# A five-layer tower on one core: weight products first, the sort at its step's end, tiles asked for ahead of a barrier, and a norm turned unsplit

**Trace summary.** The page is one execution under the profiler, slowest core; times in us unless marked ns, Lnnn a source line. Parts: engine busy times, 40 slices in busy tenths (PEclk is TensorE's granted clock), DMA queues, the critical chain, the costliest instruction groups (busy, mean ns, idle before and its releaser), DMA issues. The chain is left out here.

```text
span 1090.6 us, 24923 instructions
## 1 busy us (share of the span) xinstructions
PE 995.2 (91%) x7474; PEld 899.9 (83%) x7475; DVE 619.1 (57%) x1652; ACT 594.5 (55%) x2079; POOL 268.1 (25%) x487
## 2 busy tenths in 40 slices
PE   4989999448999999499999999999999999769998
PEld 3778988448999998488888888888888988549997
DVE  2434666613111111377777777777777776576675
ACT  1324444223434343277777777777777777565562
POOL 6522455617000000356321212122121211100000
PEclk9999999859999999699999999999999999879999
DMA  7459300171111110012000000000000000000001
GB/s 183 112 187 313 96 29 28 53 202 33 41 42 41 40 40 26 18 34 56 16 2 1 0 0 0 0 0 0 0 0 0 0 1 2 1 1 30 26 26 37
DMA packets 37373, 46.70 MB, mean 43 GB/s; under 512 B 5220, under 2 KB 33086, under 8 KB 36546
## 3 DMA queue, kind: packets, MB, share of 16 engines
q1 hardware_dynamic: 24722, 30.76, 9.4%
q0 software_dynamic: 4608, 9.44, 3.2%
q10 hardware_dynamic: 7984, 5.76, 1.7%
HBM read 28.11 MB, written 14.75 MB: 39 GB/s over the span
## 5 line engine op out<-in xcount | busy, mean ns | idle before, releaser
L1204 ACT ACTIVATE wz_a<-bank,attend_free 128x128 f32<-128x128 f32 x512 | 181.4, 367 | 121.7 <-DVE attend_free L1250 120.1
L1131 PE MATMUL bank<-tokens_turned,wz_high_and_b 128*128 128x256 f32 x384 | 108.2, 282 | 0.7 <-ACT tokens_turned L1222 0.7
L1133 PE MATMUL bank<-tokens_turned,wz_low 128*128 128x256 f32 x384 | 108.8, 283 | 0.0
L1132 PE MATMUL bank<-tokens_turned,wz_high_and_b 128*128 128x256 f32 x384 | 108.2, 282 | 0.0
L1134 PE MATMUL bank<-tokens_turned,wz_high_and_b 128*128 128x256 f32 x384 | 108.1, 281 | 0.0
L1135 PE MATMUL bank<-tokens_turned,wz_high_and_b 128*128 128x256 f32 x384 | 107.4, 280 | 0.0
L1204 ACT ACTIVATION_READ_ACCUMULATOR wz_a<-bank,attend_free 128x1 f32 x512 | 104.3, 204 | 0.0
L937 ACT ACTIVATE turned<-bank 128x384 f32<-128x384 f32 x78 | 37.4, 491 | 119.9 <-PE bank L908 119.9
L907 PE MATMUL bank<-turned 128*128 128x128 f32 x468 | 94.8, 285 | 4.6 <-issue 2.7
L1078 POOL TENSOR_TENSOR attend_free<-attend_free,keep 128x1 f32<-128x1 f32 x64 | 12.1, 190 | 350.0 <-DVE attend_free L1332 350.0
L1284 DVE TENSOR_TENSOR z<-bank,z 64x512 fp32r<-64x512 f32 x64 | 43.8, 684 | 90.7 <-ACT z L1217 90.7
(11 more groups left out here) (306 smaller groups left out, 2816.5 us busy)
## 6 DMA issues: line engine op xcount, KB each, us to landing
wide<-in_w_e SPq DMA_DIRECT2D x4, 1152.0 KB
sorted_x<-wide SPq DMA_DIRECT2D x1, 3744.0 KB, 12.4
turned<-sorted_x SPq DMA_DIRECT2D x39, 96.0 KB, 1.9
sorted_y<-turned ACTq DMA_DIRECT2D x39, 96.0 KB, 1.6
wide<-in_w_e SPq DMA_DIRECT2D x4, 768.0 KB
out<-forward_free SPq DMA_DIRECT2D x32, 96.0 KB, 1.6
keep<-rows SPq DMA_DIRECT2D x16, 189.0 KB
wz_a<-in_wz SPq DMA_DIRECT2D x1, 1632.0 KB, 7.4
```

The costliest lines, as they stand in the source:

```text
L1131: pe.matmul(o, wz[:, 0, m], src[:, AH, :], start=True, stop=False)
L1132: pe.matmul(o, wz[:, 0, m], src[:, AL, :], start=False, stop=False)
L1133: pe.matmul(o, wz_low[:, m], src[:, AH, :], start=False, stop=False)
L1204: ins = act.activation(probs[:, par, a, :], bank[i][:, S * p:S * (p + 1)], ACT.Exp, bias=neg[:, par, a:a + 1], accum_out=sums[:, par, a:a ...
```

**Starting point.**

| what | value |
|---|---|
| measured time, median of three | 1091.98 us |
| profiled execution | 1092.47 us, span 1090.6 us |
| TensorE products (PE) | 995.2 us busy, 91% |
| weight loads (PEld) | 899.9 us, 83% |
| VectorE (DVE), ScalarE (ACT), GpSimd (POOL) | 619.1, 594.5, 268.1 us |
| mean granted TensorE clock | 0.959 |

**Task.**

```python
h = _L0_tok_ref(x, wte, W_proj, ln_w, ln_b, W_val, W_out, trace0)  # embedding rows, trace memory
h = h + _L0_attn_ref(_layernorm(h), W_qkv, b_qkv)                  # linear attention with decay
h = h + _L0_ffn_ref(_layernorm(h), Ws, bs, W1, b1, W2, b2)         # 8 experts, the best one per token
h = h + _L1_attn_ref(_layernorm(h), Wqk, Wvk)                      # 16-head softmax attention
h = h + _L1_ffn_ref(_layernorm(h), w1, b1, w2, b2, router_w, router_b, w_down, w_up)
...
# _L0_ffn_ref
routes = jnp.argmax(jax.nn.softmax(xt @ Ws + bs, axis=-1), axis=-1)
h = gelu(einsum('td,edf->etf', xt, W1) + b1[:, None, :])
y = einsum('etf,efd->etd', h, W2) + b2[:, None, :]
out = take_along_axis(y, routes[None, :, None], axis=0)[0] * prob_max[:, None]
...
# _L1_attn_ref
qe = einsum('bsd,hed->bhse', e_s, Wqk)
ak = softmax(einsum('bqd,bhkd->bhqk', e_s, qe), axis=2)
hk = einsum('bhqd,hod->bhqo', einsum('bhqk,bkd->bhqd', ak, e_s), Wvk)
```

**Change tried.** In `embed` the early weight loads are dealt to two queues with a semaphore for each pair, all five products of weights stand ahead of the row loop, and gathers, norms and shifted products wait for the DMAs' own semaphores instead of for counts relayed by SyncE. The zero fill of `sorted_x` is awaited a block later. In `attend_linear` choice and sort of a group come earlier in the steps, scatters have a lag of 13, not 14, and the first three tiles are loaded ahead of the barrier. In `attend` a third-norm row is turned once in fp32 and split when it leaves PSUM (high part on ScalarE, low on VectorE), where GpSimd split it before and both parts were turned; VectorE does a substep's maxima ahead of the closing work of the substep before. The blocks end with no drain of GpSimd.

```diff
# the head of each block
-    with nc.Block() as block:
+    with nc.Block(no_gpsimd_drain=True) as block:
# embed
+            for pair, landed in zip(early_loads, k.early_in):
+                for dst, src in pair:
+                    sp.dma_start(dst[0:DB, 1, :], src[DA:D, :]).then_inc(landed, 16)
...
-                    wait(pool, landed, s - 3)
+                    wait(pool, tok_dma[s % 4], 16 * (s // 4))
...
-                pe.wait_ge(shifted, t)
+                g = (t - 1) // PAIR
+                pe.wait_ge(shift_dma[g % 4], 16 * (g // 4 + 1))
...
-                if t in AT:
-                    piece(AT[t])
# routing, attend_linear
     def on_sync(sp):
         fill(sp, range(0, EXPERTS, 2))
         sp.wait_ge(filled, 16 * EXPERTS)
+        sp.wait_ge(did, TILES_KNOWN)
+        sp.wait_ge(k.scattered, 16 * SEQS)
+        for t in range(3):
+            row = sp.value_load(k.tile_row[0:1, t:t + 1], min_val=0, max_val=SLOTS - P)
+            sp.dma_start(k.xr[:, t, :], k.sorted_x[bass.ds(row, P), :]).then_inc(k.x_dma[t], 16)
...
-    SCATTER_LAG = 14
+    SCATTER_LAG = 13
...
-            pool.wait_ge(scattered, 16 * SEQS)
...
-                if j == 0 and live(blk, 3, GROUPS):
+                if j == 3 and live(blk, 2, GROUPS):
...
-                if j == 3 and live(blk, 2, GROUPS):
+                if j == 2 and live(blk, 2, GROUPS):
                     choose(blk - 2)
-                if j == 1 and live(blk, 3, GROUPS):
+                if j == 0 and live(blk, 3, GROUPS):
                     sort(blk - 3)
# experts
-            sp.dma_start(b2, A["b2_e"].partition_broadcast(P)).then_inc(b2_in, 16)
...
+            act.dma_start(b2, A["b2_e"].partition_broadcast(P)).then_inc(b2_in, 16)
+            act.activation(warm, k.half_neg, ACT.Gelu)
# attend: GpSimd
-                    pool.tensor_copy(e3s[:, r % 2, 0, :].bitcast(F32R), e3[:, r % 2, :]).then_inc(split, 1)
-                    pool.wait_ge(split, 2 * q + 1)
-                    pool.tensor_tensor(e3s[:, r % 2, 1, :], e3[:, r % 2, :], e3s[:, r % 2, 0, :], ALU.subtract
-                                       ).then_inc(split, 1)
# attend: TensorE
-                    for i in range(4):
-                        mm = pe.transpose(bank[6][:, S * i:S * (i + 1)],
-                                          e3s[:, r % 2, i // 2, P * (i % 2):P * (i % 2) + P], k.ident)
+                    for i in range(2):
+                        mm = pe.transpose(bank[6][:, S * i:S * (i + 1)], e3[:, r % 2, P * i:P * (i + 1)], k.ident)
# attend: ScalarE
-                    act.copy(et[:, r // HG, :, S * j:S * (j + 1)],
-                             bank[6][:, :].rearrange("p (a b) -> p a b", a=4)).then_inc(t3_out, 1)
+                    act.copy(et[:, r // HG, AH:BH + 1, S * j:S * (j + 1)],
+                             bank[6][:, 0:2 * S].rearrange("p (a b) -> p a b", a=2)).then_inc(t3_high, 1)
# attend: VectorE, the order of a substep after
+                if on(n):
+                    for odd in range(2):
+                        dve.wait_ge(s_in[odd], n + 1)
+                        dve.tensor_reduce(neg[:, par, HP * odd:HP * (odd + 1)],
+                                          bank[odd][:, :].rearrange("p (a b) -> p a b", a=HP),
+                                          X, ALU.max, negate=True).then_inc(maxed[odd], 1)
+                if not lead and not (isinstance(n, int) and n == 0):
+                    close(g, c - 1, False)
+                qa, ra = seq_ahead(g, c, 0)
+                if qa is not None:
+                    add_expert(qa)
+                    if lead:
+                        statistics(qa, ra)
+                        spread(qa, ra, 0, ln3)
...
+                if on(n, -HG, N - HG):
+                    low_part(0, n, half, j)
+                    low_part(1, n, half, j)
+                q, r = seq_ahead(g, c, 2)
+                if q is not None:
+                    dve.wait_ge(t3_high, q + 1)
+                    cols = slice(S * j, S * (j + 1))
+                    dve.tensor_tensor(et[:, r // HG, AL:BL + 1, cols],
+                                      bank[6][:, 0:2 * S].rearrange("p (a b) -> p a b", a=2),
+                                      et[:, r // HG, AH:BH + 1, cols], ALU.subtract).then_inc(t3_out, 1)
```

More of the change, by code:

```diff
@@ L156, in tower @@
         k.late_in = k.sem("late_in")
-        k.fold_in = k.sem("f_weights_in")
+        k.early_in = [k.sem(f"a_early_in{i}") for i in range(4)]
         k.small_in = k.sem("b_small_in")
@@ L250, in _ @@
             sp.dma_start(k.ident, A["ident"]).then_inc(ident_in, 16)
[L252 to L257, removed]
-                    sp.dma_start(dst, src).then_inc(k.small_in, 16)
[L259 to L267, removed]
+            for pair, landed in zip(early_loads, k.early_in):
+                for dst, src in pair:
+                    sp.dma_start(dst[0:DB, 1, :], src[DA:D, :]).then_inc(landed, 16)
+            for g in range(SEQS // PAIR):
+                here = slice(PAIR * g, PAIR * (g + 1))
+                row_landed(sp, PAIR * g)
+                row_landed(sp, PAIR * g + 1)
+                wait(sp, shift_dma[g % 4], 16 * (g // 4))
+                sp.dma_start(tok2[0:S - 2, here, :], tok[2:S, here, :]).then_inc(shift_dma[g % 4], 16)
+                if g - 2 in range(len(late_loads)):
+                    dst, src = late_loads[g - 2]
+                    sp.dma_start(dst, src).then_inc(k.small_in, 16)
             sp.wait_ge(k.started, 3)
@@ L303, in _ @@
             dve.memset(ntb[0:DB1, :, 0:1], 0.0).then_inc(preset, 1)
[L304 to L307, removed]
+            dve.memset(trace, 0.0).then_inc(preset, 1)
+            for t in range(SEQS + LAG):
+                j, s = t % 8, t - LAG
+                if t < SEQS:
+                    row_landed(dve, t)
                     wait(dve, aggr, t - 7)
@@ L310, in _ @@
                     dve.bn_stats(st[:, j, :], tok[:, t, :]).then_inc(stats, 1)
[L311 to L315, removed]
+                if s >= 0:
+                    r = s % 8
+                    dve.wait_ge(rstd, s // GS + 1)
+                    wait(dve, products, s - 3)
+                    dve.tensor_scalar(nrm[:, r % 4, 0:D], tok[:, s, :], mv[:, r, 0:1], rs[:, r:r + 1],
                                       ALU.subtract, ALU.mult).then_inc(normed, 1)
-                if live(t, 0, SEQS):
+                if t < SEQS:
                     dve.wait_ge(stats, t + 1)
@@ L330, in two @@
                     mm.then_inc(signal, 1)
[L332 to L356, removed]
@@ L358, in _ @@
-            for i in range(3):
-                piece(i)
+            pe.wait_ge(k.early_in[0], EARLY)
+            two(bank[4][:, 0:EXPERTS], center, ws, slice(0, DA))
+            two(bank[4][0:DB, EXPERTS:2 * EXPERTS], center, ws, slice(DA, D), of_weights)
+            pe.wait_ge(k.early_in[1], EARLY)
+            pe.wait_ge(weights_out, 1)
+            for h in range(PAIR0):
+                two(bank[5][:, EXPERTS * h:EXPERTS * (h + 1)], wot, wc, slice(P * h, P * (h + 1)))
+            two(bank[5][:, 4 * EXPERTS:5 * EXPERTS], wvt_b, wc, slice(0, DA))
@@ new lines, in _ @@
+            two(bank[5][0:DB1, 5 * EXPERTS:6 * EXPERTS], wvt_b, wc, slice(DA, D + 1), of_weights)
+            pe.wait_ge(k.early_in[2], EARLY)
+            two(bank[2][:, 0:D + 1], wq, wk, slice(0, DA))
+            two(bank[3][0:DB1, 0:D + 1], wq, wk, slice(DA, D + 1), of_weights)
+            pe.wait_ge(k.early_in[3], EARLY)
+            pe.wait_ge(weights_out, 2)
+            for h in range(PAIR0):
+                at = (D + 1) * (h % 2)
+                two(bank[4 + h // 2][:, at:at + D + 1], wpt, lt, slice(P * h, P * (h + 1)),
+                    of_weights if h == PAIR0 - 1 else None)
@@ L360, in _ @@
+            pe.wait_ge(weights_out, 3)
+            two(bank[2][:, :], lt, wpt, slice(0, DA))
+            two(bank[3][0:DB1, :], lt, wpt, slice(DA, D + 1), of_weights)
             pe.wait_ge(ident_in, 16)
@@ L398, in piece @@
                     act.copy(proj[0:DB1, 1, :], bank[3][0:DB1, :]).then_inc(weights_out, 1)
-            for dst, src in early_loads:
-                act.dma_start(dst, src).then_inc(k.fold_in, 16)
-            for i in range(3):
+            for pair, landed in zip(early_loads, k.early_in):
+                for dst, src in pair:
+                    act.dma_start(dst[:, 0, :], src[0:DA, :]).then_inc(landed, 16)
+            for i in range(5):
                 piece(i)
@@ L500, in routing @@
     tile_no = k.consts[0:1, P + EXPERTS:P + EXPERTS + TILES]
-    w = k.turned.again()
+    w = k.turned.again(SEQS * (S + 1))
     mx, total, low, ex = w.take(SEQS), w.take(SEQS), w.take(SEQS, EXPERTS), w.take(SEQS, EXPERTS)
@@ L537, in on_vector @@
         after = k.ends[:, :, GS]
[L538 to L542, removed]
+        then(dve.tensor_copy(k.fill_row[0:1], after[0:1]), False)
+        then(dve.memset(zeros, 0.0), False)
+        assert count[0] == FILLS
```

(167 more changed lines are left out.)

81 lines of the change are left out of this document (23 added, 58 removed).

**Effect.** The edit hardly moved the run time (+0.37%).

The change makes the kernel a little slower: 1094.91 us (median of 20 runs, 1090.64 to 1101.88) against 1091.45 us for the kernel before (20 runs), a ratio of 1.0037 with a 95% interval of 1.0023 to 1.0051. The profiled execution has a span of 1095.1 us, against 1090.6 before.

The account below looks back on a forecast made before the run. Attention was taken as bound by TensorE, the stages ahead by chains through GpSimd, DMA and barriers; gains of 8 (attention) + 2 (its entry) + 5 (sort and experts) + 3 (rows) + 2 (barriers) = 20 us gave 1072 us, from 1060 to 1083.

Parts of the forecast that it names:

- Attention: In attention, third-norm rows turned once take 64 transposes away, at 0.11 to 0.15 us each: 7 to 9 us, likely 8.
- a shorter entry: At attention's entry, TensorE waits 13.7 us for GpSimd's split; without the split, about 2 us gained.
- The way to the other side: In attention, query products wait 1 us for VectorE's new subtraction in each of 32 sequences: 32 us lost, about 1104 us.
- Rows: In the row stage, gathers wait for their own semaphores and products of weights leave the loop: about 3 us gained.
- a short stop: In the rows, GpSimd's gathers stop between 11.88 and 15.54 us, against a usual distance of 1.25 us: 2.4 us lost.
- Entry of the experts: Tiles asked for ahead of the barrier, sort earlier, no drain: some 5 us off TensorE's 18.5 us wait.
- Sort and barriers: Sort a step earlier, counted within the experts' some 5 us; fewer waits at the other barriers, about 2 us gained.

**Why the prediction was wrong.**

I forecast 1072 us, from 1060 to 1083, and gave slower 6 chances in 100. The kernel took 1094.91 us, 0.37% more than before. The main cause is that the last two products of weights were moved ahead of the row loop: with these two alone put back, and all else of the change kept, the kernel took 1082.82 us, 0.9895 of the kernel before, and the stage after the rows (the fold) began at 62.5 us and not at 75.2. The second cause is the experts' bias load, which now starts in the same instant as the loads of the attention weights: with it alone put first the kernel took 1087.11 us, 0.9971 of the kernel before. With either one repaired the change is a gain, of 1% and of 0.3%; the second is barely clear of nothing, its interval ending at 0.9998.

**Attention: right.** I counted 7 to 9 us for 64 transposes less (at my 0.11 to 0.15 us each it is 7.0 to 9.6) and 2 us for a shorter entry. From the first query product to the last score product the time fell from 488.7 to 481.4 us, by 7.3; from the experts' end to the first query product it fell from 17.1 to 13.8 us, by 3.3. The attention part put alone into the kernel before took 1080.88 us against 1092.01. No run has the transposes without VectorE's new order, but from 550 to 850 us the busy time of these transposes fell from 12.0 to 7.6 us for 20 sequences, which is 7.0 us for 32, and TensorE waited for nothing there before and 1.6 us after, so a better order had nothing to win in that stretch. The way to the other side that I named, TensorE waiting 1 us a sequence for the new subtraction, didn't happen: it takes 414 ns, and TensorE waited 2.0 us for it in the whole run.

**Rows: the step that failed.** I wrote that the gathers would lose a short stop and that taking the products of weights out of the loop would help, about 3 us in all. I took products moved out of a loop for products off the path. In the loop they cost little: with the two put back, VectorE waited 0.7 us for TensorE in the whole stage. Ahead of the loop no row can be turned before they are done. The two pieces held TensorE from 18.7 to 34.0 us; VectorE, which must not overwrite a normed row before its product, waited 14.4 us; GpSimd works in order, with a group's deviations between its gathers, and waited 11.94 us for VectorE; and the remaining sixteen gathers, four and a group's deviations every 6.4 us, set the end.

That GpSimd's waits for the norms set the end shows in all eight traces: the fold starts at 59.5 to 62.4 us plus the sum of these waits (10.3 us before, 14.1 in the change, 1.9 with the two products back). So I had also sized the old loss wrongly: I saw a stop of 2.4 us. The rest of the change to the rows is good for 8.7 us (71.2 to 62.5 with the two products back), and the products took 12.7. The runs don't separate the parts of these 8.7 us, loads on two queues and waits for the DMAs' own semaphores; TensorE's first product came at 14.53 us before and at 5.6 us after. Nor do they separate the place of the products from their pace: the same two pieces took 8.1 us in the loop and 15.3 us ahead of it. When GpSimd's work on deviations alone was put a group later, so that four more gathers went out first, the stop fell to 6.86 us and the fold began 3.1 us earlier; the kernel took 1089.70 us.

**Entry of the experts: the other step that failed.** I wrote that asking for the first tiles ahead of the barrier would take 5 us off TensorE's wait of 18.5 us, and that the bias load and VectorE's copy of weights would keep the rest. I missed that these two ended as late as the tiles did. The wait names the last releaser only. Before, the bias was issued at 226.78 us and VectorE's first weight copy, which waits for it, started at 231.84; the tiles let the transposes start at 231.11 and the first expert product came at 232.50:

```profile
226.78 0.34 SPq L869 DMA_DIRECT2D turned<-in_b_e  x1
...
231.11 0.48 PE L914 MATMUL bank<-keep,turned 128*128 128x128 f32 x1 [18.46 <-DMA turned<-sorted_x]
...
231.84 0.56 DVE L963 COPY turned<-wide 128x768 f32 x1 [4.53 <-issue]
...
232.50 0.77 PE L907 MATMUL bank<-turned 128*128 128x128 f32 x2 [0.70 <-ACT turned L946]
```

Bias and tiles were level, so bringing only the tiles forward could gain nothing by itself. After, the tiles are there at the barrier's end (232.66 us), but the bias runs beside the attention weights and the copy starts 11.5 us behind its issue. Put first on SyncE's queue it needs 5.5 us, and with the attention weights later, still on ScalarE's queue, 5.2 us. The Trainium skill says in DMA: Bandwidth & Descriptors, "Issuing engines are not separate DMA queues", that DMAs of different engines run on the same 16 DMA engines and interleave; the trace agrees, 11.5 us beside the weights and 5.2 us without. From the last scatter to the first expert product it took 11.1 us before, 18.4 us in the change, and still 12.3 us with the bias first and 12.0 us with the attention weights later: a load that needs over 5 us and begins behind the barrier leaves no gain to the tiles in front of it. The tiles even hold the barrier up: SyncE issues them from 229.55 to 232.14 us and hardly has to wait for the other engines then. Its wait at the block's end, before and after, was

```profile
SPq L611 <- PEq L611: 5.8, 1, 5.8
```

```profile
SPq L597 <- PEq L597: 0.2, 1, 0.2
```

So the bias is issued 6.2 us behind the last scatter, 5.4 us before the change, though the drain of GpSimd is gone.

**Sort and barriers: nothing gained.** From the first product of linear attention to the last scatter it took 139.5 us before and 140.2 after, with the sort a step earlier. In both traces GpSimd issues nine scatters in a row, some 1.26 us apart, behind its last arithmetic (210.2 us before, 215.5 after); whether that is why the earlier sort gained nothing was not tested. From the fold's first product to that of linear attention it was 10.6 us and is 11.0, with no drain. I had 2 us for the barriers.

In the two traces the sum is 4.0 (rows) + 0.4 (fold) + 0.7 (sort) + 7.2 (experts' entry) + 2.5 (experts, where TensorE waited 2.9 us for one copy of VectorE) - 3.3 - 7.3 (attention) + 0.3 (end) = 4.5 us, the difference of the spans.

**What to carry to other kernels.**

Work that leaves a loop isn't off the path: ask which engine was idle beside it in the loop, and what starts late when it stands in front. In a chain of in-order engines the price appears where the slowest stream (here the gathers) stops, not where the work was moved; size it by the sum of the stops over the stage, not by the first one. Before a load is brought forward, look for every operand of the first instruction behind it: a wait names the one that came last, and another may be level with it; and a load that was first in line must not be given company when it is moved.

**What the runs showed of the hardware.**

- A load of 768 KB suffers from larger ones started in the same instant on another queue: it landed 10.5 us after its issue beside the three loads of attention weights (3264 KB), 4.1 us without them, and 4.4 us when it was issued 0.4 us ahead of them on their own queue.
- VectorE's copy of 768 columns takes 0.56 us, but while GpSimd splits the attention weights single copies take longer, up to 5.54 us in the change. The row of 250.39 us lasts until just after GpSimd's instruction of 249.90 has ended:

```profile
249.90 2.90 POOL L873 CAST wz_high_and_b<-wz_a 128x3264 fp32r<-128x3264 f32 x1 [22.51 <-DMA wz_b<-in_wz]
...
250.39 2.83 DVE L952 COPY turned<-wide 128x768 f32 x1 [5.66 <-PE bank L895]
```

  The Trainium skill says in SBUF — State Buffer, "Who interferes with whom", that a VectorE copy can take a port pair which it shares with GpSimd, and that whoever issues first has the pair for its whole instruction while the other is blocked; the trace agrees, 2.83 us for a copy of 0.56. TensorE waited 2.9 us for this copy.
- Early in the run (18.7 to 26 us, in the change) TensorE took 0.95 us for a pair of products that took 0.52 us in the loop (23 to 27 us, with the two products back), yet the granted clock reads 1.00 in both stretches, so that row doesn't explain the difference; the cause stays open.
- With the two products of weights back in the row loop, the granted clock fell to its lower level (1.2 GHz) at the start of linear attention, and the stretch from its first product to its first product of scores and values took 18.4 us, 14.7 in the change. The same happened in three other traces (18.3 to 20.2 us) and not before the change nor in the other two (14.6 to 14.7 us). Columns of the view by stretches: us, busy of each engine, granted clock, DMA share, GB/s.

```profile
70.00:75.00 5.00, 3.43 (x19) 2.63 (x18) 1.27 (x9) 0.81 (x3) 0.00 (x0) 1.00 0.16 21
75.00:80.00 5.00, 4.17 (x12) 3.10 (x13) 1.81 (x7) 0.65 (x2) 1.82 (x6) 0.52 0.96 317
80.00:85.00 5.00, 5.00 (x20) 4.30 (x19) 1.67 (x6) 1.50 (x6) 2.06 (x5) 0.50 1.02 387
```

  TensorE was busy for 3.43 of the 5 us before it fell. In the change it was busy for only 2.89 of the 5 us from 85 to 90 us, and the clock stayed at 1.00; why it fell in one and not in the other stays open.
